# Two-layer transformer block: max rows sent before the loads of a later head, K parts stored five times, and the causal mask of the max pass moved from TensorE to VectorE

### What does this kernel compute?

```python
# attention 0 (q and k get a rotary embedding first)
scores = jnp.einsum('bhnd,bhmd->bhnm', q, k) / jnp.sqrt(jnp.float32(d))
weights = jax.nn.softmax(scores, axis=-1)
inter = jnp.einsum('bhnm,bhmd->bhnd', weights, v)
# attention 1 (causal)
scores = jnp.einsum('bqhd,bkhd->bhqk', Q, K) / math.sqrt(D_K)
scores = jnp.where(causal, scores, -jnp.inf)
attn = jax.nn.softmax(scores, axis=-1)
out = jnp.einsum('bhqk,bkhd->bqhd', attn, V)
```

### What was edited?

Five things change in the attentions. (1) In step n SP sends the max rows of head n+2 instead of head n+1, ahead of the load of head n+4; the rows of heads 0 and 1 go before the loop. (2) The K parts are stored as (0, 1, 2, 0, 1), five stores of a block for three, so that one transfer with overlapping source windows loads what three loaded. (3) A maximum is split in two bf16 parts, not three: two POOL operations for four, two row transfers for three. (4) In the second attention the max pass has no mask matmuls; DVE reads the tile and a wall of masks with `tensor_tensor_reduce`, which adds and takes the maximum, and writes the sum to `junk`, which nothing reads. The mask of the pass for the exponentials stays on PE. (5) DVE increments a semaphore, which nothing waits for, before each such operation.

```diff
--- before.py
+++ after.py
@@ -56,7 +56,9 @@
 NO_ROOM = float(2 * SLOTS)
 CONST_COLS = 4 * P + 2 * E + TILES[0] + P + 2 * HALVES + 2 * NT
 HOT_CHUNKS = 4
-LOADS = 2 + PARTS
+LOADS = 3
+MAX_PARTS = 2
+STORED = ((0, 1, 2), (0, 1, 2, 0, 1))
 
 
 class Steps:
@@ -206,6 +208,7 @@
             self.ring_out = new("ring_out")
             self.row_done = new("row_done")
             self.msplit = new("msplit")
+            self.seen = new("seen")
             self.pool_step = new("pool_step")
             self.mf_ready = new("mf_ready")
             self.nrm_done = new("nrm_done")
@@ -340,11 +343,12 @@
         qs = sb("qs", [P, RING, N], BF16)
         ks = sb("ks", [P, RING, N], BF16)
         vr = sb("vr", [P, RING, (NKT - 1) * VW + VM])
+        wall, junk = sb("wall", [P, BLK]), sb("junk", [P, 12, BLK], BF16)
         osb = sb("osb", [P, 2, QW])
         rowmax = sb("rowmax", [P, RING, 2, NKT])
         mf = sb("mf", [NKT, 2, P])
-        mrest, nil = sb("mrest", [NKT, P]), sb("nil", [NKT, P])
-        mp = sb("mp", [NKT, RING, PARTS, P], BF16)
+        nil = sb("nil", [NKT, P])
+        mp = sb("mp", [NKT, RING, MAX_PARTS, P], BF16)
         rec = sb("rec", [P, 2, NKT // 2])
         cq = sb("cq", [32, 2, BLK])
         ckv = xn[0:32, :, :].rearrange("p t d -> p (t d)")
@@ -352,7 +356,7 @@
         ps = ctx.enter_context(nc.psum_tensor("ps", [P, 8, BLK], F32))
 
         qp = nc.dram_tensor("q_parts", [HEADS, PARTS * DH, N], BF16).ap()
-        kp = nc.dram_tensor("k_parts", [HEADS, PARTS * DH, N], BF16).ap()
+        kp = nc.dram_tensor("k_parts", [HEADS, len(STORED[1]) * DH, N], BF16).ap()
 
         xd = nc.dram_tensor("tokens_in", [T, D], F32).ap()
 
@@ -387,36 +391,34 @@
                 for w, dst in ((0, qp), (1, kp)):
 
                     sp.wait_ge(s.parts_ready, 2 * j + w + 1)
-                    d = dst[b * H:(b + 1) * H, :, c0:c0 + BLK].rearrange("h (a d) t -> a h d t", a=PARTS)
-                    for a in range(PARTS):
-                        sp.dma_start(d[a], parts[:, w, a, :]).then_inc(s.parts_out[w], 16)
+                    d = dst[b * H:(b + 1) * H, :, c0:c0 + BLK].rearrange("h (a d) t -> a h d t", d=DH)
+                    for place, a in enumerate(STORED[w]):
+                        sp.dma_start(d[place], parts[:, w, a, :]).then_inc(s.parts_out[w], 16)
 
             for w in range(2):
-                sp.wait_ge(s.parts_out[w], 16 * NB * PARTS)
+                sp.wait_ge(s.parts_out[w], 16 * NB * len(STORED[w]))
 
             def load(n, slot):
 
                 q_src = qp[bass.ds(n, 1), :, :].rearrange("o p t -> (o p) t")
-                k_src = [kp[bass.ds(n, 1), a * DH:(a + 1) * DH, :].rearrange("o p t -> (o p) t")
-                         for a in range(PARTS)]
+                k_one = kp[bass.ds(n, 1), 0:PARTS * DH, :].rearrange("o p t -> (o p) t")
+                k_src = bass.AP(k_one.tensor, k_one.offset, [[DH * N, PARTS], [N, PARTS * DH], [1, N]])
                 v_src = vall[:, bass.ds(n, 1), :, :].rearrange("p o k d -> p (o k d)")
                 sp.dma_start(qs[0:KQ, slot, :], bcast(q_src, 0, PARTS)).then_inc(s.qk_in[slot], 16)
-                for a in range(PARTS):
-                    sp.dma_start(ks[a * 24:(a + 1) * 24, slot, :],
-                                 bcast(k_src[a], 0, PARTS)).then_inc(s.qk_in[slot], 16)
+                sp.dma_start(ks[0:KQ, slot, :], k_src).then_inc(s.qk_in[slot], 16)
                 sp.dma_start(vr[:, slot, 0:NKT * VW], v_src).then_inc(s.qk_in[slot], 16)
 
             def max_rows(n, slot):
 
                 sp.wait_ge(s.msplit, n + 1)
-                for a in range(PARTS):
+                for a in range(MAX_PARTS):
                     sp.dma_start(qs[KM + a:KM + a + 1, slot, :].rearrange("o (q c) -> o q c", c=P),
                                  mp[:, slot, a, :]).then_inc(s.m_in[slot], 16)
 
             def step(i, r):
                 n = i * ROUND + r
-                if type(i) is not int or n + 1 < HEADS:
-                    max_rows(n + 1, (r + 1) % RING)
+                if type(i) is not int or n + 2 < HEADS:
+                    max_rows(n + 2, (r + 2) % RING)
                 if type(i) is not int or n + RING < HEADS:
 
                     sp.wait_ge(s.pv_done, (n + 1) * NKT)
@@ -427,6 +429,7 @@
             for r in range(RING):
                 load(r, r)
             max_rows(0, 0)
+            max_rows(1, 1)
             rounds(engine_loop(sp), step)
 
         def sp_ffn(sp, s):
@@ -597,7 +600,7 @@
                         act.wait_ge(s.r_ready, 4 * j + 2 * w + a + 1)
                         if a == 0 and j >= 1:
 
-                            act.wait_ge(s.parts_out[w], 16 * PARTS * j)
+                            act.wait_ge(s.parts_out[w], 16 * len(STORED[w]) * j)
                         nc.scalar.copy(parts[:, w, a, :], qk_f[:, 2 + 2 * w + a, :]).then_inc(s.p_copied, 1)
 
             def evacuate(n, slot):
@@ -803,11 +806,7 @@
                 if m == 0:
 
                     pe.wait_ge(s.qk_in[slot], 16 * LOADS * (i * (ROUND // RING) + (r + 2) // RING + 1))
-                diag = s.causal and c + w == (q + 1) * P
-                mm = in_columns(bank, 0, w, qs[0:KM, slot, q * P:(q + 1) * P], ks[0:KM, slot, c:c + w], True, not diag)
-                if diag:
-                    mm = in_columns(bank, w - P, w, ident_bf, maskS, False, True)
-                return mm
+                return in_columns(bank, 0, w, qs[0:KM, slot, q * P:(q + 1) * P], ks[0:KM, slot, c:c + w], True, True)
 
             def turn_max(n, slot, bank):
 
@@ -838,7 +837,7 @@
                 n, slot = i * ROUND + r, r % RING
                 if kt == 0:
 
-                    pe.wait_ge(s.m_in[slot], 16 * PARTS * (i * (ROUND // RING) + r // RING + 1))
+                    pe.wait_ge(s.m_in[slot], 16 * MAX_PARTS * (i * (ROUND // RING) + r // RING + 1))
                 if type(i) is not int or n or kt >= 2:
 
                     pe.wait_ge(s.exp_done, n * NKT + kt - 1)
@@ -974,9 +973,8 @@
 
                     pool.wait_ge(s.st_done, ST0 + (n - RING) * NKT + 1)
                 link(v.tensor_tensor(mp[:, slot, 0, :], mf[:, par, :], nil[:], ALU.add))
-                link(v.tensor_tensor(mrest[:], mf[:, par, :], mp[:, slot, 0, :], ALU.subtract))
-                link(v.tensor_tensor(mp[:, slot, 1, :], mrest[:], nil[:], ALU.add))
-                v.tensor_tensor(mp[:, slot, 2, :], mrest[:], mp[:, slot, 1, :], ALU.subtract).then_inc(s.msplit, 1)
+                v.tensor_tensor(mp[:, slot, 1, :], mf[:, par, :], mp[:, slot, 0, :],
+                                ALU.subtract).then_inc(s.msplit, 1)
 
             def step(i, r):
                 n = i * ROUND + r
@@ -984,7 +982,7 @@
                     split_max(n + 1, (r + 1) % 2, (r + 1) % RING)
 
             split_max(0, 0, 0)
-            rounds(lambda count: st.loop(count, 3 * ROUND), step)
+            rounds(lambda count: st.loop(count, ROUND), step)
 
         @block.gpsimd
         def _(pool):
@@ -1011,7 +1009,9 @@
 
             link(v.memset(ks[64:P, :, :], -1.0))
             link(v.memset(qs[64:P, :, :], 0.0))
-            link(v.tensor_copy(cbf[:], consts[:, 0:4 * P]))
+            v.tensor_copy(cbf[:], consts[:, 0:4 * P])
+            v.memset(wall[:, 0:BLK - P], 0.0)
+            link(v.tensor_copy(wall[:, BLK - P:BLK], consts[:, 2 * P:3 * P]))
             dve.sem_inc(c_ready, 1)
             dve.wait_ge(x_in, 16)
 
@@ -1316,6 +1316,11 @@
                 def reduce(i, r, bank, m):
                     q, c, w = s.pieces.scores[m]
                     slot = (r + 2) % RING
+                    if s.causal and c + w == (q + 1) * P:
+                        dve.sem_inc(s.seen, 1)
+                        return v.tensor_tensor_reduce(out=junk[:, m, 0:w], in0=ps[:, bank, 0:w], in1=wall[:, BLK - w:BLK],
+                                                      scale=1.0, scalar=NEG, op0=ALU.add, op1=ALU.max,
+                                                      accum_out=rowmax[:, slot, c // BLK, q:q + 1])
                     return v.tensor_reduce(rowmax[:, slot, c // BLK, q:q + 1], ps[:, bank, 0:w], AX.X, ALU.max)
 
                 def whole_rows(i, r, place):
```

### What does the profiler show before the change?

One profiled execution on the slowest core, in us unless ns is written; L12 is line 12 of the kernel. 1 busy time (PEld: TensorE's weight loads), 2 busy tenths in 40 slices (PEclk: granted clock), 3 DMA queues, 4 the chain that ended last, 5 costly groups with the idle time before them and its releaser, 6 DMA issues.

```text
span 2890.8 us, 79605 instructions
## 1 busy us (share of the span) xinstructions
PE 2213.3 (77%) x30216; PEld 1374.0 (48%) x30216; DVE 1730.5 (60%) x3840; ACT 1326.5 (46%) x2260; POOL 805.8 (28%) x1108
## 2 busy tenths in 40 slices
PE   1778168998998999965882387369989899995773
PEld 0667023443443444444772286135555555553663
DVE  6200777997998999964006700657667677776302
ACT  2433233776776777753332322225545455553321
POOL 0577200111111111104773177001111111110574
PEclk8899587999999999987996599659999999997797
DMA  3455221010100000113553122330111111111224
GB/s 92 144 166 158 65 77 37 31 31 29 31 31 27 31 31 31 30 31 107 168 170 87 50 74 73 81 91 31 35 33 36 32 36 36 38 33 45 53 80 116
DMA packets 148655, 186.17 MB, mean 64 GB/s; under 512 B 40480, under 2 KB 106944, under 8 KB 148160
## 3 DMA queue, kind: packets, MB, share of 16 engines
q1 hardware_dynamic: 129856, 143.41, 16.5%
q0 software_dynamic: 18432, 37.79, 4.9%
HBM read 133.66 MB, written 41.94 MB: 61 GB/s over the span
## 4 chain that ended last, share of the span: by engine, by line
PE 40%; DVE 16%; POOL 13%; SPq 12%; issue 8%; DMA 8%; ACT 1%; POOLq 0%; DVEq 0%; ACTq 0%
PE ps L796 19%; PE ps L870 9%; POOL results L939 7%; POOL work L930 6%; SPq L405 5%; DMA qs<-mp 4%; SPq L413 3%; PE ps L713 3%; PE ps L725 3%; DVE rowmax L1319 3%; DMA work<-tokens_in,token_of 2%; SPq L403 2%; DVE sums L1039 1%; SPq L407 1%; DVE xnT L1162 1%
## 5 line engine op out<-in xcount | busy, mean ns | idle before, releaser
L1319 DVE TENSOR_REDUCE rowmax<-ps 128x1 f32<-128x512 f32 (+3 forms) x1792 | 1066.2, 632 | 244.3 <-PE ps L796 241.4
L620 ACT ACTIVATE work<-ps 128x1024 f32<-128x1024 f32 (+7 forms) x1024 | 856.0, 838 | 624.8 <-PE ps L796 612.4
L796 PE MATMUL ps<-ks,qs 96*32 96x512 bf16 (+3 forms) x7168 | 770.9, 369 | 36.5 <-DMA vr<-vall 15.1
L796 PE MATMUL ps<-qs,ks 128*32 128x512 bf16 (+3 forms) x7168 | 662.0, 360 | 59.4 <-DMA qs<-mp 44.9
L870 PE MATMUL ps<-work,vr 128*32 128x256 f32 (+1 forms) x6656 | 644.1, 376 | 3.8 <-issue 3.5
L976 POOL TENSOR_TENSOR mp<-mf,nil 8x128 bf16<-8x128 f32 x128 | 57.3, 448 | 1434.5 <-DVE mf L1334 1434.5
L796 PEld LDWEIGHTS ps<-ks,qs 96*32 96x32 bf16 x7168 | 234.1, 94 | 381.9 <-DVE rowmax L1319 305.4
L930 POOL DMA_INDIRECT work<-tokens_in,token_of x288 | 279.6, 971 | 416.4 <-DVE token_of L1182 329.6
L796 PE MATMUL ps<-cbf 128*32 128x128 bf16 x4096 | 356.4, 222 | 0.2 <-issue 0.2
L796 PEld LDWEIGHTS ps<-qs,ks 128*32 128x32 bf16 x7168 | 250.8, 97 | 169.7 <-issue 77.0
L939 POOL DMA_INDIRECT results<-work,row_of x288 | 281.4, 977 | 95.3 <-issue 83.8
(11 more groups left out here) (175 smaller groups left out, 1667.1 us busy)
## 6 DMA issues: line engine op xcount, KB each, us to landing
wts<-in_experts SPq DMA_DIRECT2D x80, 578.0 KB, 3.9
qs<-q_parts SPq DMA_DIRECT2D x128, 144.0 KB
ks<-k_parts SPq DMA_DIRECT2D x384, 48.0 KB
work<-results SPq DMA_DIRECT2D x64, 256.0 KB, 5.1
tokens_in<-xn SPq DMA_DIRECT2D x8, 1024.0 KB, 5.1
wts<-in_experts SPq DMA_DIRECT2D x16, 512.0 KB, 4.1
q_parts<-parts SPq DMA_DIRECT2D x48, 128.0 KB, 2.3
k_parts<-parts SPq DMA_DIRECT2D x48, 128.0 KB, 2.3
```

Source lines behind the costliest of these rows:

```text
L620: nc.scalar.activation(ws[:, kt, lo:N], st[:, lo:N], ACT.Exp, scale=s.scale).then_inc(s.exp_done, 1)
L796: mm = nc.tensor.matmul(ps[own, bank, c0:c1], weights[:, own], moving, start=start, stop=stop, skip_group_check=True)
L1319: return v.tensor_reduce(rowmax[:, slot, c // BLK, q:q + 1], ps[:, bank, 0:w], AX.X, ALU.max)
```

### What were the times without the change?

| what | value |
|---|---|
| median of 3 | 2896.26 us (2892.24 to 2896.43) |
| profiled execution | 2892.65 us, span 2890.8 us, mean granted clock 0.89 |
| PE, DVE, ACT, POOL busy | 77%, 60%, 46%, 28% of the span |
| first attention, 500 to 600 us | PE 98.18, DVE 91.55, ACT 70.53 of 100 us; clock 1.00 |
| second attention, 2100 to 2200 us | PE 87.81, DVE 64.71, ACT 48.42 of 100 us; clock 0.95 |
| second attention, 2500 to 2600 us | PE 96.09, DVE 72.91, ACT 55.20 of 100 us; clock 1.00 |
| chain that ended last, 2100 to 2128 us | SP's queue: K loads 25.8%, max rows 14.5%, Q loads 9.6%, V loads 6.8%; max rows in flight 16.6%; PE at L796 13.1% |

### What did the forecast say?

The prediction took a chain of waits through SP to bound the second attention, PE and DVE the first. It summed 2896 - 62 (second attention) - 10 (first attention) + 19 (K stores) to about 2843 us, range 2775 to 2910.

### Faster or slower?

New time over old: 1.0351, so slower.

The changed kernel takes 2997.44 us (median of 4 runs, 2992.99 to 3000.34) against 2896.35 us (also 4 runs), a ratio of 1.0351 with a 95% interval of 1.0333 to 1.0369: 101 us slower, where 53 us faster was forecast. The profiled execution has a span of 2991.2 us, 100.4 us more than before.

What follows compares the result with a forecast made beforehand.

Steps and rivals of the forecast that it cites:

- a second loop through SP: Second attention: max rows sent ahead delay the load, which the next step's first max matmul awaits; 9.4 to 9.6 us a head.
- From max matmul to split: Term of the second loop through SP: first max matmul to the split's start, 2.0 us.
- the issues of the two rows: Term of the second loop through SP: issuing two max rows, about 1.4 us.
- The load: Term of the second loop through SP: Q, one K and V issued in 2.4 us, then V's flight, 2.6 us.
- PE would need about 7 us a head: Second attention: dropping the max pass's mask matmuls, half of 356.4 us, saves PE 2.8 us a head, leaving about 7.
- the low end of the range: 2775 us: the case in which the load comes in time and DVE alone paces the second attention.
- DVE would need 8 to 8.5 us: Second attention, a head: DVE, busy about 7.6 us, needs 8 to 8.5 with a second operand in eight of twelve passes.
- the combined operation ran at half rate: Strongest counter-case: diagonal passes add about 2.7 us a head, DVE needs 10.5 or more, about 2925 us; chance of slower 0.16.
- One turn of the old loop: Second attention before the change: the chain of waits through SP takes 10.6 us a head.
- The extra K stores: Set-up: two more K stores of about 0.6 us for each of 16 blocks cost 19 us.
- The first attention would be 10 us faster: First attention, held by PE and DVE at 12.6 us a head: fewer late max rows give back about 10 us.
- The granted clock: Part of the slower case: with DVE needing 10.5 us or more a head, waits lower the granted clock.

### Why was the prediction wrong?

The main cause: the load of head n+4 now stands in SP's list behind the max rows of head n+2, whose maxima are split only in the next step, and the first max matmul of the step after that waits for this load. In the second attention this loop takes 11.8 us a head where the old one took 10.4, and 63 heads make 90 of the 101 us. With SP's old order put back alone the changed kernel took 2872.9 us for 2997.4; with the new order alone, and nothing else of the change, the kernel before took 3188.0 us for 2899.8.

- **The forecast saw that a second loop through SP would appear.** Right. It named its members: max matmul, turn, split, rows, load, next max matmul.
- **It gave this loop 9.4 to 9.6 us.** This is the step that failed, and within it one term, the load. From max matmul to split was put at 2.0 us and measured 1.96, the two POOL operations at 1.0 and 0.97, the issues of the two rows at 1.4 and 1.69 (with the queue's own steps up to the first load). The load was put at 5.0 us, 2.4 of issue and 2.6 of flight, and measured 7.01 (6.6 in the turn before). The flight of V had been read from the start of the first attention as if it were a fixed time after the last issue. There Q's issue began at 445.44 us and V landed at 451.95: 6.5 us, with five issues. With three issues the load took 7.0 us, and with K loaded by three transfers again, so five issues, 6.95. Issue time taken out of a load whose data are the limit comes back as flight. With 7.0 for 5.0 the forecast's own sum would have been 11.4 to 11.6 us a head, and slower its result.
- **Why the load is that long.** It is not its bytes alone. With the source rows of Q and K only read in another order (24 outermost, not three), the same bytes landed within 4.0 us of the first issue, for 7.1, at the start of the first attention; the head of the second attention fell to 9.64 us, and the whole changed kernel took 2857.2 us, 37 us less than the kernel before. That this is near the 2843 us of the forecast does not bear it out: there PE, busy for 583 of 607 us, sets the pace, and the forecast had put PE at 7 us a head.
- **PE would need about 7 us a head without the masks of the max pass.** Wrong, though it did not decide the outcome. The forecast subtracted half of the 356.4 us for which the group of mask matmuls was busy, 2.8 us a head, from PE's time. With this mask moved alone, PE's busy time in the second attention fell from 602.2 to 584.2 us at the same clock, 0.3 us a head: matmul groups overlap in time (before, they add up to 1576 us where PE is busy for 602). PE is busy for about 9.3 us a head, so the kernels without a slow load stop at 9.64, and the low end of the range, with DVE alone as the pace, was out of reach.
- **DVE would need 8 to 8.5 us, and if the combined operation ran at half rate the time would be about 2925 us.** The danger named was not the one that came. The combined operation takes 691 ns for 512 columns, as the plain one does (689), and 82 ns more to read its accumulator. In the 744 us after the change DVE was busy for 462.5 us, 7.3 us a head, and before for 7.2, not 7.6. Moving the mask alone took 12 us off, from 2899.8 to 2887.3.
- **One turn of the old loop was put at 10.6 us.** That is one turn, at 2101 us; the mean over 63 heads is 10.39. Even with its own 9.4 to 9.6 the gain would have been 0.8 to 1.0 us a head, 50 to 62 us.
- **The extra K stores would cost 19 us.** Right: 10.9 and 9.0 us more up to the two attentions, and undoing them gave back 9.2 and 9.7.
- **The first attention would be 10 us faster.** Right in kind: 5.6 us. Its pace was 12.3 us a head, not 12.6. The new loop exists there too, but takes no longer than the 12.2 us that PE and DVE need: PE waited for a load 3 times, 0.6 us in all.
- **The granted clock.** The forecast tied a lower clock to DVE as the limit; it came with the loop. After the change the mean granted clock was 0.93 in the second attention for 0.98, and the same matmuls took 625 us for 583 with the old order put back, where the clock was 0.98 again. With the lower clock PE stood still 57 times, for up to 2.7 us, waiting for a load. The loop did not become longer by it: its part on PE and DVE, from max matmul to split, measured 1.96 us, for 2.0 before.

### What carries over to other kernels?

When a queue issues in order, write down for each issue what it waits for and who waits for what stands behind it: moving a small urgent transfer ahead of a large one also makes the large one wait for the small one's inputs (here 288 us). Price a transfer from its first issue to its landing, and ask if issue or data is its limit before subtracting issues. A group's busy time is not what PE saves when its small matmuls overlap others; compare the engine's total, at equal clock. And before a slow load is put down to its bytes, read the same bytes in another order: here that alone took 140 us off the changed kernel.

### What did the runs show of the hardware?

- The order of a transfer's dimensions set its speed: three groups of 24 rows of 2 KB moved at 74 to 82 GB/s, 24 groups of three at 200 to 276 GB/s in bursts. The Trainium skill, DMA: Bandwidth & Descriptors, section Why a DMA increments its semaphore by 16 and not by 1, gives the rule: a transfer uses the largest number of engines up to 16 that divides the outermost dimension of both sides. That is 3 for the old source beside 72 partitions, and 12 for the new one. The trace agrees with the direction and about with the size: the DMA engines were busy for 1 or 2 tenths of their time on the plateau (3 of 16 would be 0.19) and for 6 or 7 in the bursts (12 of 16 would be 0.75). It does not show the engines one by one.
- A 2 KB transfer did not pass a load of 324 KB issued just ahead of it. Issued by ScalarE, which began 0.3 us after SP had issued the load, it landed after 4.22 us, when the load's traffic had ended; behind the load on SP's own queue after 3.98 us; in the kernel before after 2.17. There the load has five issues, and its traffic went on for some 1.4 us after the rows' issue, against some 3.2 us behind the load of three issues. The Trainium skill, DMA: Bandwidth & Descriptors, section Issuing engines are not separate DMA queues, says that another issuing engine saves only the time of the issue; the trace agrees: the changed kernel took 2873.0 us with the max rows issued by ScalarE, and 2872.9 with SP's old order.
- The combined add and maximum of VectorE took as long as the plain maximum, 691 ns for 689 at 512 columns, and a separate accumulator read of 82 ns.
- In the loop of the changed kernel SP's queue took 0.77 to 0.80 us to issue a transfer of 72 rows of 2 KB, 0.57 for the 128 rows of V, and 0.65 to 0.71 for a max row in pieces of 256 B.
